# Order of two loads, two outputs behind a second set of M, and the last half store on ACT's queue

### What is the reference?

```python
B_req, A_req = B[adapter_ids], A[adapter_ids]           # one of 64 adapters of rank 16 for each batch
Bx  = einsum('bni,bri->bnr', x, B_req)
y   = einsum('bnr,bor->bno', Bx, A_req)                 # scaling 1.0
# ffn of y:
result = einsum('bnd,od->bno', y, W_base) + b_base      # W_base is 2048 x 2048
probs  = softmax(einsum('bnd,ed->bne', y, W_gate))      # 8 experts
route  = top 2 of probs, made to sum to 1
h      = einsum('bnd,erd->bner', y, ffn_A) * route
return x + result + einsum('bner,eor->bno', h, ffn_B) * 0.5
```

### Which lines change?

Four things are changed. The load of W's slice (0, 1) is issued right behind SP's gathers of A and no longer waits for the first of them, and W's slice (3, 0) is issued ahead of x's quarter (1, 2). In batches 3 and 4 outputs 6 and 7 come between the second set of M and the four outputs that follow ACT's copies strip by strip; those are now outputs 8 to 11, and the banks of the outputs are renumbered to suit. The second half of the last output is stored by ACT's queue and ACT waits for it. The warm-up has six matmuls of 512 columns and one of 128 in place of seven of 512.

```diff
@@ -33,7 +33,7 @@
 B_SLOTS = 2
 Z_SLOTS = 3
 SP_STORES = 4
-WARM_UP = 7
+WARM_UP = 6
 SP_GATHERS, ACT_GATHERS, POOL_GATHERS = (0, 1, 2), (3, 4, 5), (6, 7)
 
 
@@ -77,9 +77,8 @@
             + [3, 4, 0, 1, 2, 3, 4, 0, 1, 2, 3, 4]
             + [0, 1, 2, 3, 0, 1, 2, 3] + [4, 5, 0, 1] + [2, 3, 4, 5]
             + [0, 1, 2, 3, 4, 5, 0, 1]
-            + [2, 3, 4, 5, 4, 5, 0, 1, 2, 3, 4, 5, 0, 1, 2, 3]
-            + [4, 5, 0, 1, 4, 5, 0, 1, 2, 3, 4, 5, 0, 1, 2, 3]
-            + [(4 + n) % 6 for n in range((BATCH - 5) * CH)])
+            + [2, 3, 4, 5, 4, 5, 4, 5, 0, 1, 2, 3, 4, 5, 0, 1] * 2
+            + [(2 + n) % 6 for n in range((BATCH - 5) * CH)])
 OUT_NUMBER = {at: n for n, at in enumerate(OUT_ORDER)}
 
 OUT_BEFORE = [max([m for m in range(n) if OUT_BANK[m] == OUT_BANK[n]], default=None) for n in range(BATCH * CH)]
@@ -186,6 +185,7 @@
         x_loaded = [sem(f"x_loaded{i}") for i in range(ALL_SLOTS)]
         x_stored = [sem(f"x_stored{i}") for i in range(ALL_SLOTS)]
         last_stored = sem("last_stored")
+        half_stored = sem("half_stored")
         w_used = sem("w_used")
         warm_ready = sem("warm_ready")
         desc_step = sem("desc_step")
@@ -236,6 +236,11 @@
         def x_chunk(b, c):
             return x_at[X_SLOT[b, c // QC]][:, c % QC, :]
 
+        def store_half(eng, h):
+            eng.wait_ge(out_ready, BATCH * CH + h)
+            eng.dma_start(out[BATCH - 1, QUARTERS - 1, :, QC - 1, half(h)], x_chunk(BATCH - 1, CH - 1)[:, half(h)]).then_inc(
+                [last_stored, half_stored][h], 16)
+
         @block.sync
         def _(sp):
             sp.dma_start(ids_sb[:, :], ids).then_inc(ids_loaded, 16)
@@ -249,9 +254,10 @@
             sp.wait_ge(ids_loaded, 16)
             for b, index in load_ids(sp, SP_GATHERS):
                 gather_a(sp, b, index, a_first if b == SP_GATHERS[0] else a_loaded)
+            load_w(0, 1)
 
             sp.wait_ge(a_first, 16)
-            for s in range(1, QUARTERS):
+            for s in range(2, QUARTERS):
                 load_w(0, s)
 
             def load_b(b):
@@ -283,8 +289,8 @@
             load_x(1, 0)
             load_w(2, 3)
             load_x(1, 1)
+            load_w(3, 0)
             load_x(1, 2)
-            load_w(3, 0)
             load_x(1, 3)
             load_w(3, 1)
             load_b(2)
@@ -320,10 +326,8 @@
                     sp.dma_start(out[b, q, :, c:c + n, :], x_at[X_SLOT[b, q]][:, c:c + n, :]).then_inc(last_stored, 16)
                     c += n
                     pieces += 1
-            for h in range(HALVES):
-                sp.wait_ge(out_ready, BATCH * CH + h)
-                sp.dma_start(out[BATCH - 1, QUARTERS - 1, :, QC - 1, half(h)], x_chunk(BATCH - 1, CH - 1)[:, half(h)]).then_inc(last_stored, 16)
-            sp.wait_ge(last_stored, 16 * (pieces + HALVES))
+            store_half(sp, 0)
+            sp.wait_ge(last_stored, 16 * (pieces + 1))
 
         @block.gpsimd
         def _(pool):
@@ -446,6 +450,8 @@
                 copy_bx(b)
                 exp(b)
                 copy_zt(b)
+            store_half(act, 1)
+            act.wait_ge(half_stored, 16)
 
         @block.vector
         def _(dve):
@@ -577,6 +583,7 @@
             warm = z_sb[:, :, :, :].rearrange("p t e r -> p (t e r)")
             for n in range(WARM_UP):
                 pe.matmul(out_ps[0][:, :], warm[:, 0:P], warm, start=True, stop=True)
+            pe.matmul(out_ps[0][:, 0:P], warm[:, 0:P], warm[:, 0:P], start=True, stop=True)
 
             def multiply_w(q, s):
                 if q >= 2 and s == 0:
@@ -742,8 +749,9 @@
                 multiply_out(b, 4, 6)
                 set_copied(one, 1)
                 multiply_m(other, 1)
-                multiply_out_behind(other, 1, b, 6)
-                multiply_out(b, 10, 13)
+                multiply_out(b, 6, 8)
+                multiply_out_behind(other, 1, b, 8)
+                multiply_out(b, 12, 13)
                 turn_z(b + 1)
                 multiply_out(b, 13, 16)
             for b in range(5, BATCH - 1):
```

### What did one profiled run look like?

One profiled execution on the slowest core, in us unless ns is written; L12 is line 12 of the kernel. 1 busy time (PEld: TensorE's weight loads), 2 busy tenths in 40 slices (PEclk: granted clock), 3 DMA queues, 4 the chain that ended last, 5 costly groups with the idle time before them and its releaser, 6 DMA issues.

```text
span 246.2 us, 2878 instructions
## 1 busy us (share of the span) xinstructions
PE 237.9 (97%) x1107; PEld 102.0 (41%) x1107; DVE 123.0 (50%) x252; ACT 32.8 (13%) x64; POOL 22.6 (9%) x49
## 2 busy tenths in 40 slices
PE   7999999999999999999999999899989999999993
PEld 3433653333543444444343533343334344344441
DVE  0100040000536273395583980986198669659984
ACT  1300002230200400101300104300430010010000
POOL 2000020000001000100020030012001201101000
PEclk9999999999999999999999999999999999999999
DMA  5999999999999999989999999967887994833996
GB/s 204 359 402 418 416 422 418 419 422 415 421 420 423 423 419 386 426 334 307 381 346 421 425 421 428 383 284 285 328 329 298 331 391 174 362 149 165 383 390 259
DMA packets 15680, 88.57 MB, mean 360 GB/s; under 512 B 2162, under 2 KB 4594, under 8 KB 5682
## 3 DMA queue, kind: packets, MB, share of 16 engines
q1 hardware_dynamic: 10226, 58.14, 59.2%
q0 software_dynamic: 4128, 29.62, 29.5%
q10 hardware_dynamic: 1312, 0.62, 0.9%
HBM read 54.82 MB, written 33.55 MB: 359 GB/s over the span
## 4 chain that ended last, share of the span: by engine, by line
PE 84%; DMA 12%; SPq 1%; ACT 0%; DVE 0%; issue 0%; DVEq 0%
PE out_ps L652 32%; PE g_ps L593 17%; PE g_ps L652 14%; DMA m_sb<-WT 10%; PE bx_ps L621 10%; PE out_ps L607 3%; PE out_ps L602 3%; PE tok_ps L629 3%; PE tok_ps L667 2%; PE bx_ps L635 1%; DMA m_sb<-A 1%; SPq L221 1%; ACT m_sb L399 0%; DMA ids_sb<-ids 0%; PE g_ps L602 0%; PE g_ps L607 0%
## 5 line engine op out<-in xcount | busy, mean ns | idle before, releaser
L652 PE MATMUL out_ps<-zt_sb,m_sb 128*128 128x512 f32 x176 | 82.2, 599 | 1.6 <-ACT m_sb L399 1.6
L545 DVE SCALAR_TENSOR_TENSOR x_sb<-out_ps,bias_sb,x_sb 128x512 f32<-128x512 f32 x78 | 57.3, 748 | 28.6 <-PE out_ps L652 23.6
L593 PE MATMUL g_ps<-m_sb,a_sb 128*128 128x512 f32 x128 | 57.8, 598 | 0.9 <-DMA m_sb<-WT 0.9
L652 PEld LDWEIGHTS out_ps<-zt_sb,m_sb 128*128 128x128 f32 x176 | 32.2, 190 | 42.9 <-issue 36.7
L652 PE MATMUL g_ps<-zt_sb,m_sb 128*128 128x512 f32 x78 | 37.4, 594 | 0.0
L593 PEld LDWEIGHTS g_ps<-m_sb,a_sb 128*128 128x128 f32 x128 | 23.5, 190 | 30.2 <-issue 27.0
L545 DVE SCALAR_TENSOR_TENSOR x_sb<-g_ps,bias_sb,x_sb 128x512 f32<-128x512 f32 x33 | 24.4, 748 | 10.0 <-PE g_ps L652 7.7
L621 PE MATMUL bx_ps<-x_sb,b_sb 128*32 128x512 f32 x224 | 26.0, 595 | 0.0
L360 POOL DMA_DIRECT2D out<-x_sb x24 | 12.8, 532 | 105.5 <-DVE x_sb L545 105.5
L652 PEld LDWEIGHTS g_ps<-zt_sb,m_sb 128*128 128x128 f32 x78 | 14.6, 190 | 17.2 <-issue 15.5
L399 ACT ACTIVATE m_sb<-out_ps 128x512 f32<-128x512 f32 x28 | 14.5, 603 | 28.5 <-PE out_ps L607 28.5
(11 more groups left out here) (75 smaller groups left out, 96.6 us busy)
## 6 DMA issues: line engine op xcount, KB each, us to landing
x_sb<-xT SPq DMA_DIRECT2D x28, 1024.0 KB, 12.4
out<-x_sb POOLq DMA_DIRECT2D x24, 1024.0 KB, 9.0
m_sb<-WT SPq DMA_DIRECT2D x16, 1024.0 KB, 13.3
out<-x_sb SPq DMA_DIRECT2D x7, 512.0 KB, 4.0
m_sb<-xT SPq DMA_DIRECT2D x3, 1024.0 KB, 14.7
out<-m_sb POOLq DMA_DIRECT2D x3, 1024.0 KB, 8.4
m_sb<-EgT SPq DMA_DIRECT2D x1, 1088.0 KB, 13.6
be_sb<-BeT SPq DMA_DIRECT2D x1, 1024.0 KB, 11.7
```

The lines of the kernel that those rows point to most:

```text
L545: dve.scalar_tensor_tensor(out=x, in0=out_bank[OUT_BANK[n]][:, :], scalar=bias_sb[:, c:c + 1], in1=x, op0=ALU.add, op1=ALU.add).then_inc(o ...
L593: mm = pe.matmul(g_ps[q % 2][:, :], a_sb[:, c, :, :].rearrange("p b r -> p (b r)"), w_ring[:, s, i, :], start=(c == 0), stop=(c == CH - 1))
L652: pe.matmul(out_bank[OUT_BANK[n]][:, :], m_sb[:, b // STRIPS, c // QC, b % STRIPS, (c % QC) * P:(c % QC + 1) * P], zt_sb[:, b % Z_SLOTS, : ...
```

### How long did it take before?

| | before |
|---|---|
| median of 3 runs | 246.86 us (246.39 to 247.22) |
| profiled execution, its own time | 247.85 us |
| span of the profile | 246.2 us |
| TensorE (PE) busy | 237.9 us, 97% |
| VectorE (DVE) busy | 123.0 us, 50% |
| ACT busy | 32.8 us, 13% |
| GpSimd (POOL) busy | 22.6 us, 9% |
| HBM traffic | 54.82 MB read, 33.55 MB written |
| mean granted TensorE clock | 0.998 of full speed |

### Did it help?

The kernel now needs 1.2% more time.

| | before | changed |
|---|---|---|
| median of 4 runs | 246.81 us (246.39 to 247.22) | 250.82 us (248.56 to 252.82) |
| ratio | | 1.0116, 95% interval 1.0059 to 1.0173 |
| profiled execution, its own time | 247.85 us | 249.91 us |
| span of the profile | 246.2 us | 248.3 us |
| mean granted TensorE clock | 0.998 | 0.984 |

The account below looks back on a forecast made before the run. TensorE was taken to bound the kernel, busy 237.9 of 246.2 us. Waits for M 1.6, W net 0.5 and tail 0.2 sum to 2.3 us, so 246.86 becomes about 244.6 us, range 243.8 to 245.8.

Parts of the forecast that it names:

- I expect A 0.3 to 1 us later, which gives back part: net 0.5 us: At the start, W's early slice shares DMA engines with A's gathers; A's delay leaves 0.5 us of the W gain.
- 0.9 us of waits: TensorE's two waits for W's slices (0, 1) and (3, 0), 0.9 us in total, were to go.
- The gain that the early load was to bring: W's slice (0, 1), landing at 13.96 us when TensorE had just run out, issued about 1.5 us earlier to remove its wait.
- The two waits of 0.8 us for ACT's copies of M: Behind the second set of M, two outputs covering 1.7 us of TensorE remove both waits: 1.6 us, all on the path.
- The wait of 0.5 us for slice (3, 0): The wait ending at 67 us goes, as W's slice (3, 0) has one 1 MB transfer of x fewer ahead.
- The tail: At the end, the second store starts on ACT's queue once its half is ready, about 0.2 us earlier.
- The counter-case: Slice (0, 1) holds A back by its whole 2.5 us; ends near 247.4 us; chances 0.06 within 0.3%, 0.02 slower.
- 0.7 us for the x slice that comes later: In the counter-case, the x slice now loaded later holds the next batch's product by another 0.7 us.

### Why was the prediction wrong?

Main cause, as measured: issuing W's slice (0, 1) early made the last gathers of A land late, which starts the first product late and in most runs drops TensorE to half clock. With that one load put back, and everything else of the change kept, the kernel took 244.44 us (ratio 0.9896, interval 0.9851 to 0.9940), where the whole change took 250.82 us (ratio 1.0116) and, in a later comparison, 248.43 us (1.0010). With the early load alone, added to the kernel before, it took 249.97 us (1.0068, interval 1.0026 to 1.0111).

**The step that failed: "I expect A 0.3 to 1 us later, which gives back part: net 0.5 us".** The prediction saw that the slice would share the DMA engines with the gathers, and sized the delay too small. VectorE's copies of A began at 11.95 us and not at 9.35 in the profile of the changed kernel, 2.6 us later; in four other profiles with the early slice and the old gathers they began at 11.5 to 13.1 us. Its own figures didn't give 0.5 us either: 0.9 us of waits less 0.3 to 1 us is -0.1 to 0.6 us. The packets show how so little can wait so long. At 9 us 36 packets of ACT's queue were left, 0.03 MB of them, and A had landed only at 11.87 us. By bytes, 0.03 MB at the 400 GB/s of this stretch is less than 0.1 us. But the last 1 KB packets start 0.35 us apart, which is one of them (0.05 us) and one 8 KB packet of W (0.31 us) in turn, and the last one needed over six such turns. The Trainium skill, "DMA: Bandwidth & Descriptors", section "Queues, rings and completion order", says that each DMA engine goes round the queues that have work and changes only at the end of a packet; the trace agrees, by these steps of 0.35 us. When one of ACT's three gathers was moved to SP's queue, ahead of the same early slice, the copies began at 9.40 us and the kernel took 244.91 us.

**What was missing: the clock.** The prediction had no term for it; of the warm-up, the matmuls on zeros that TensorE runs until A is there, it asked only whether they hold up the first product, and not whether they end too early. In the changed kernel TensorE finished its warm-up at 8.7 us and stood for 3.6 us; the granted clock fell to 0.50 in the windows from 12 us on and was back at 1.00 only behind 18 us. The first five slices of W took 20.35 us, against 17.40 us in the kernel with the load put back: 3.0 us more, beside the 2.3 us of later start. A second profile of the changed kernel had 3.0 us of idle time and 19.10 us, one of the kernel before with the early load added 3.4 and 18.83, and one of the changed kernel with a warm-up matmul more had 1.7 us of idle time, kept its clock and took 17.41 us. In none of the other profiles, with 0.8 us of idle time or less, did it fall. It was no accident of one run: the mean granted clock was 0.993 or less in 12 of 14 runs of the changed kernel, and never below 0.996 in the 41 runs of the kernel before for which it is on record. The two runs of the changed kernel that kept 0.996 took 245.92 and 246.74 us, the other eight on that chip 248.14 to 250.07 us. The scatter of 4 us says less: the four runs with the load put back lay within 0.12 us, but the kernel before ranged over 2.5 and 3.2 us at full clock, from a cause that wasn't traced. The Trainium skill, "TensorE: Matmul & The Clock Gate", section "What's actually happening", says that the half rate is the default and activity lifts it, and the trace agrees: the warm-up's weight loads took 0.34 us at first and 0.19 us from 4.90 us on, the granted clock was 0.50 after the idle time and 1.00 again behind 18 us, after 6 us of products.

The two parts account for the loss between two profiled executions, that of the changed kernel (span 248.3 us) and that with the load put back (242.7 us): 2.4 us of later start and 3.0 us at half clock, 5.4 of 5.6 us. How they share the loss in the medians isn't settled, since the runs that lose the clock may also be those with the latest A. Where the clock fell, the profiles put 1.4 to 3.0 us on it and 2.3 to 3.5 us on the start. With a warm-up of ten matmuls the clock held (17.17 us for the five slices) and the kernel took 247.40 us (ratio 1.0018), but that warm-up ran about 0.8 us past the moment when A was ready, and in one of ten runs the clock fell even so.

**The gain that the early load was to bring was 0.4 us at most,** the wait for that slice in the kernel before, and the kernel with the load put back didn't show even that wait.

**What was right.** The two waits of 0.8 us for ACT's copies of M are gone in every profile that has the two outputs between. The wait of 0.5 us for slice (3, 0) is gone too, and x's slice that now comes later held nothing up. The kernel with only the early load undone confirms the sum of these: it is 2.8 us below the kernel before on the same chip, of which 2.1 are these waits, and 0.4 the wait for slice (0, 1), absent in that profile; the remaining 0.3 us were not traced. That its 244.44 us lie so near the predicted 244.6 us is in part chance, as the prediction's sum had other terms.

**The tail: 0.2 us expected, none seen.** The second half's issue ended 0.3 us sooner after VectorE's last write, but the span still ended 3.3 to 3.5 us behind that write in the six profiles with ACT's store, and 3.4 us in the two without it.

**The counter-case** in the prediction had A late by the slice's whole 2.5 us and ended at 247.4 us. It named the right two parties, the slice and the gathers of the other queues, and the chances of no gain, 0.06 for within 0.3% and 0.02 for slower, were too small. Its 2.5 us match the measured 2.6 us by luck: they are the transfer time of the slice, while the trace shows small packets taking turns with large ones, and delays of 2.1 to 3.8 us in five profiles. Its other term, 0.7 us for the x slice that comes later, wasn't seen, and it had no clock in it. Behind the start TensorE is busy nearly without a gap: the 0.9 us of waits for W were all that could take up a late start.

### What carries over to other kernels?

Before a large load is moved forward, look at what small transfers of other queues are still open at that moment and who waits for the last of them; price the delay by packets that alternate (here one of 1 KB each 0.35 us on an engine), not by bytes, or put the small transfers ahead of the large one in the same queue. Where an engine's warm-up was fitted to a landing time, a later landing costs twice, once as idle time and again as clock. And a wait that a trace shows on a saturated DMA (0.4 us here) may be absent in the next run, and it is a weak reason to take on such a risk.

### What was not expected of the hardware?

- The 36 last packets of ACT's queue, 0.03 MB, took from 9 to 11.87 us beside 8 KB packets of another queue, with steps of 0.35 us from one 1 KB packet to the next at the end; with one gather fewer in that queue the delay was gone (9.40 us).
- A beside the early slice comes at another time in each run: the copies of it began at 11.46, 11.64, 11.95, 12.00 and 13.10 us in five profiles; without the early slice, or with the gather moved, at 9.35, 9.51 and 9.40 us.
- The granted clock fell after idle times of 3.0 to 3.6 us and stayed at 1.00 over one of 1.7 us; at half clock the first five slices took 1.4 to 3.0 us more.
